# TensorE's step order, and a first-layer bias moved into the second layer's relu

## What was changed

In both passes TensorE's step becomes: transpose the next group's nodes, project, transpose the edges, then load the window numbers and do both halves of `multiply`. In a1 the two bias products of each group are dropped (`bare`), its output is stored without bias, and a2 adds a1's bias in the activation that makes the relu (`owed`).

```diff
@@ weights
+        if "owed" in cv:
+            cv["owed_col"] = pr.sb(pr.ctx, f"{n}_owed", [P, 1])
...
+            for cv in convs:
+                if "owed" in cv:
+                    sp.dma_start(cv["owed_col"][:, :], cv["owed"].rearrange("(p a) -> p a", a=1)).then_inc(s_owed.sem, 16)
+                    sp.wait_ge(s_owed.sem, 16)
@@ narrow_pass, multiply
-                if split:
+                if split and not bare:
                     pe.matmul(halves(s)[:, 2 * u:2 * u + 2, 0, :], pr.two_rows[:, :], cv["bias_row"][:, 0:2, :],
                               start=True, stop=False, skip_group_check=True)
...
-                                  start=(not split and (biased or not norm) and t == 0 and k == 0), stop=False,
+                                  start=(k == 0 and (t == 2 * u if split else t == 0) and (bare or biased or (not split and not norm))), stop=False,
@@ TensorE's step (in wide_pass the same, without "flat is None")
-                if g is not None:
-                    at = places(g)
-                    if not is_last(g) and flat is None:
-                        turn_nodes(g.plus(1))
-                    multiply(g, at, 0)
+                if g is not None and not is_last(g) and flat is None:
+                    turn_nodes(g.plus(1))
                 q = turned_before(g, p)
                 if q is not None:
                     project(q)
                 if p is not None and not is_last(p):
                     turn_edges(p.plus(1))
                 if g is not None:
+                    at = places(g)
+                    multiply(g, at, 0)
                     multiply(g, at, 1)
@@ narrow_pass, edges_full (nodes_full in the same way)
-                act.activation(e_full[:, p.slot(2), :, :].rearrange("p k n -> p (k n)"), e_turned[:, 0:kt * 2 * P],
-                               FUNC).then_inc(s_efull.sem, 1)
+                to, frm = e_full[:, p.slot(2), :, :].rearrange("p k n -> p (k n)"), e_turned[:, 0:kt * 2 * P]
+                if owed is not None:
+                    act.activation(to, frm, FUNC, bias=owed[:, :]).then_inc(s_efull.sem, 1)
+                else:
+                    act.activation(to, frm, FUNC).then_inc(s_efull.sem, 1)
@@ build
-            dict(name="a1", ..., split=True, Wl=a_wl1, Wr=a_wr1, b=a_b1),
+            dict(name="a1", ..., split=True, bare=True, Wl=a_wl1, Wr=a_wr1, b=a_b1),
...
-                 res=x),
+                 owed=a_b1, res=x),
```

More of the change, by code:

```diff
@@ L453, in weights @@
         s_pe, s_out, s_mid = pr.counter("w_turned"), pr.counter("w_done"), pr.counter("w_mid")
+        s_owed = pr.counter("w_owed", 16)
         block = c.enter_context(nc.Block())
@@ L589, in narrow_pass @@
     biased = cv.get("biased", False)
+    bare = cv.get("bare", False)
+    owed = cv.get("owed_col")
     R = 3 if flat is not None else 2
@@ L864, in nodes_full @@
                         wait(act, s_product, g.n(-1))
-                    act.activation(t_full[:, s, k, :], turned[(s * kt + k) % 2][:, :], FUNC).then_inc(s_full.sem, 1)
+                    bank = turned[(s * kt + k) % 2]
+                    if owed is not None:
+                        act.activation(t_full[:, s, k, :], bank[:, :], FUNC, bias=owed[:, :]).then_inc(s_full.sem, 1)
+                    else:
+                        act.activation(t_full[:, s, k, :], bank[:, :], FUNC).then_inc(s_full.sem, 1)
             def to_ring(p):
@@ L1281, in step @@
                     turn_nodes(At(0))
[L1282 to L1286, removed]
+                if g is not None and not is_last(g):
+                    turn_nodes(g.plus(1))
                 q = turned_before(g, p)
@@ L1816, in build @@
         convs = [
-            dict(name="a1", h=x, out=h1, relu=False, w=1, f_out=128, turned=True, flat=x_flat, split=True, Wl=a_wl1, Wr=a_wr1, b=a_b1),
+            dict(name="a1", h=x, out=h1, relu=False, w=1, f_out=128, turned=True, flat=x_flat, split=True, bare=True, Wl=a_wl1, Wr=a_wr1, b=a_b1),
             dict(name="a2", h=h1, out=o1, relu=True, w=1, f_out=128, turned=True, Wl=a_wl2, Wr=a_wr2, b=a_b2,
-                 res=x),
+                 owed=a_b1, res=x),
             dict(name="b1", h=x1, out=g1, relu=False, w=1, f_out=256, turned=False, Wl=b_wl1, Wr=b_wr1, b=b_b1),
```

## What the kernel has to compute

```python
def _sage_conv(x, src, dst, Wl, bl, Wr):
    msg_sum = segment_sum(x[src], dst)
    deg = segment_sum(ones, dst)
    mean = msg_sum / maximum(deg, 1.0)[:, None]
    return mean @ Wl.T + bl + x @ Wr.T
...
h = relu(_sage_conv(x, ..., W1l, b1l, W1r))       # a1
h = _sage_conv(h, ..., W2l, b2l, W2r)             # a2
x = layernorm(x + h)
...
h = relu(_sage_conv(x, ..., W1l, b1, W1r))        # b1, 128 -> 256
h = relu(_sage_conv(h, ..., W2l, b2, W2r))        # b2, 256 -> 256
h = _sage_conv(h, ..., W3l, b3, W3r)              # b3, 256 -> 128
x = layernorm(x + h)
```

## The kernel as it stood

| | |
|---|---|
| median of three runs | 5071.59 us (5070.79 to 5072.54) |
| profiled execution | 5075.33 us, span 5073.3 us |
| TensorE matmul busy | 4771.0 us (94%) |
| VectorE busy | 3561.7 us (70%) |
| ScalarE busy | 2555.8 us (50%) |
| GpSimd busy | 2553.9 us (50%) |
| DMA | 1007.21 MB, mean 199 GB/s |

### One profiled run, no edit

How to read it: one execution, slowest core, us unless ns; L and a number is a source line. 1 busy time by engine, 2 the same in 40 slices (tenths; PEclk the granted TensorE clock), 3 DMA queues, 4 the chain that set the end, 5 groups by cost and what they waited for, 6 DMA issues and landing times. The chain is left out here.

```text
span 5073.3 us, 154819 instructions
## 1 busy us (share of the span) xinstructions
PE 4771.0 (94%) x40438; PEld 4674.4 (92%) x40439; DVE 3561.7 (70%) x10023; ACT 2555.8 (50%) x7254; POOL 2553.9 (50%) x3137
## 2 busy tenths in 40 slices
PE   1788888999998999999899999999999899999999
PEld 0688887999998999999899999999999899999999
DVE  4677776888887999999666666666666455555555
ACT  0344445888885444444333333333333467766666
POOL 1777775556654445454332222332221666666664
PEclk9999999999998999999999999999999999999999
DMA  1577776888886666666555555555555677777776
GB/s 29 149 201 201 201 202 187 238 237 238 237 238 176 207 204 206 205 207 206 178 177 176 178 178 178 177 176 177 178 179 165 199 235 237 237 236 236 234 237 203
DMA packets 1247004, 1007.21 MB, mean 199 GB/s; under 512 B 69844, under 2 KB 1177713, under 8 KB 1246902
## 3 DMA queue, kind: packets, MB, share of 16 engines
q1 hardware_dynamic: 1171190, 825.23, 52.9%
q0 software_dynamic: 75712, 180.66, 12.0%
HBM read 645.48 MB, written 360.13 MB: 198 GB/s over the span
## 5 line engine op out<-in xcount | busy, mean ns | idle before, releaser
L1320 ACT ACTIVATE f_ring_b<-f_e_product_b,t_rec_all 128x256 f32 (+1 forms) x784 | 329.4, 471 | 838.0 <-PE f_e_product_b L1275 838.0
L1247 PE MATMUL f_product_b<-b_r_all,f_t_hi_b 128*128 128x256 f32 x2352 | 725.4, 308 | 0.2 <-DVE f_rows_out_b L1374 0.2
L1251 PE MATMUL f_product_b<-b_r_all,f_t_lo_b 128*128 128x256 f32 x2352 | 663.8, 282 | 0.0
L1249 PE MATMUL f_product_b<-b_r_all,f_t_hi_b 128*128 128x256 f32 x2352 | 662.0, 281 | 0.0
L1178 POOL TENSOR_TENSOR f_held_b<-ones_all 1x1 f32<-1x1 f32 x382 | 73.0, 191 | 1159.2 <-ACT f_e_idx_b L1300 1052.4
L1315 ACT ACTIVATE f_t_hi_b<-f_turned_b 128x512 fp32r<-128x512 f32 x588 | 330.5, 597 | 643.5 <-PE f_turned_b L1219 643.4
L1355 DVE SCALAR_TENSOR_TENSOR f_t_lo_b<-f_turned_b,f_t_hi_b 128x512 fp32r<-128x512 f32 x588 | 387.8, 687 | 365.7 <-ACT f_t_hi_b L1315 365.7
L1254 PE MATMUL f_product_b<-f_ring_b,f_onehot_b 128*128 x3136 | 625.4, 280 | 0.0
L938 DVE TENSOR_TENSOR m_onehot_b<-iota_all,t_win_all 128x512 f32<-128x512 f32 (+1 forms) x392 | 252.1, 644 | 482.7 <-PE m_product_b L814 482.7
L806 PE MATMUL m_product_a<-a_r_all,m_t_full_a 128*128 128x128 f32 x3136 | 587.7, 274 | 0.0
L938 DVE TENSOR_TENSOR m_onehot_a<-iota_all,t_win_all 128x512 fp32r<-128x512 f32 (+3 forms) x784 | 485.0, 619 | 143.9 <-PE m_product_a L814 134.4
(11 more groups left out here) (218 smaller groups left out, 13425.1 us busy)
## 6 DMA issues: line engine op xcount, KB each, us to landing
g<-f_rows_out_b SPq DMA_DIRECT2D x392, 512.0 KB
f_rows_in_b<-g SPq DMA_DIRECT2D x196, 512.0 KB
m_rows_in_b<-g SPq DMA_DIRECT2D x196, 512.0 KB
m_t_full_a<-in_x_flat_dram SPq DMA_DIRECT2D x196, 256.0 KB
h<-m_rows_out_a SPq DMA_DIRECT2D x196, 256.0 KB
m_rows_in_a<-h SPq DMA_DIRECT2D x196, 256.0 KB
m_res_in_a<-in_x_dram SPq DMA_DIRECT2D x196, 256.0 KB
x<-m_rows_out_a SPq DMA_DIRECT2D x196, 256.0 KB
```

The lines of the kernel that those rows point to most:

```text
L1247: pe.matmul(to, t_hi[:, s, k, cols], cv["r2"][:, k, 0, :], start=(t % per == 0 and k == 0), stop=False, skip_group_check=True)
L1249: pe.matmul(to, t_hi[:, s, k, cols], cv["r2"][:, k, 1, :], start=False, stop=False, skip_group_check=True)
L1251: pe.matmul(to, t_lo[:, s, k, cols], cv["r2"][:, k, 0, :], start=False, stop=False, skip_group_check=True)
```

## On the chip

New time over old: 1.0622, so slower.

The changed kernel takes 5388.23 us (median of 8 runs, 5382.44 to 5395.5) against 5072.29 us (8 runs, 5070.79 to 5077.47) before: a ratio of 1.0622, 95% interval 1.061 to 1.0633. That is 316 us more.

The account below looks back on a forecast made before the run. It took GpSimd to set a1's pace after the change and TensorE to be busy all the time in b1. 5072 - 40 (a1) + 40 (b1) + 3 (others) gave about 5075 us, 5045 to 5108 in 8 of 10 cases.

Parts of the forecast that it names:

- a1, forecast 40 us faster: First layer: TensorE alone drops below 3 us a group, GpSimd sets the pace; 0.15 to 0.24 us saved per group.
- The bias products: First layer, TensorE: 74.7 us of idle time stood before these two products per group; dropping them was part of 40 us less.
- b1, forecast 40 us slower: Third layer, wide: about half of a 0.4 us projection stall is lost per group, 0.2 us x 196.
- The stall of the projection behind VectorE's ring slots: Third layer: projection comes 0.23 us too early for the slots, plus 0.1 to 0.25 us for release and weight load.
- the strongest way to slower: Load before first half unhidden after TensorE stalls; b1 loses 0.35 us a group, a1 held at 3.15: 5115 us; slower 0.38.
- a2, forecast within a few microseconds: Second layer: grouped with b2 and b3 as having longer steps or slack, moving only a few microseconds.
- The others have longer steps or slack: Layers a2, b2 and b3: they move a few microseconds, entered in the sum as 3 us more.

## Looking back

### Why the prediction was wrong

The forecast was 5075 us (5045 to 5108), no measurable change; measured were 5388 us.

The main cause of the 316 us is the place of the window numbers' load on TensorE, together with the waits that the new order put just ahead of it. The load takes 0.59 us, and about 1.0 us pass from its start to the first product that needs it. Before, it started while or just before the last products of the previous group went in. Now it stands behind the edge transposes, which wait until another engine has emptied their PSUM bank, and it starts only 0.15 us after that is done: in all of the middle 150 groups of a1, 144 of a2 and 75 of b1, and in none of the two layers that did not lose time. In those groups too little work is left for TensorE to cover the load. With the load alone put back to the head of the step, and the new order kept, the kernel took 5148.62 us: 240 of the 316 us were gone.

- **a1, forecast 40 us faster, measured 168 us slower (632.9 to 800.5 us).** The step that failed was the claim that, with the load moved behind the edge matmuls, TensorE alone would drop below 3 us a group and GpSimd would then set the pace; a group took 4.13 us. The claim put the cost of the load in its new place at nothing. It counted TensorE's work and looked for waits at the products only. It missed that the edge transposes need ScalarE to empty their PSUM bank, and that ScalarE does that behind its copy of the low part of the group just finished. As long as the first half of the products stood between, this cost nothing. In the new order the transposes are held until 0.05 us after ScalarE is done, and the load, behind them, adds its whole price: 0.52 us idle, then 1.09 us from the transposes to the first product. With ScalarE's two operations swapped, and nothing else, a1 took 619.4 us.
- **The bias products.** That removing them is a gain was right, the size was not: alone they gave 15 us in a1, not 40, since GpSimd then stopped a1 at 3.17 us a group (busy or between its gathers for 479 of 500 us). The prediction took 3.03 us, the pace of 99 instructions in 100 us from 200 us on, for its limit; over the layer it did not hold it. Its later pace was read as 3.23 us, where 92 instructions in 100 us give 3.26.
- **b1, forecast 40 us slower, measured 126.** The stall of the projection behind VectorE's ring slots was seen and its size was about right: with the load at the head of the step b1 lost 47 us, and the projection started 0.15 us behind the slots in 125 of 150 groups, within the 0.1 to 0.25 us estimated for release and weight load. The missing term, 79 us, is the load. The prediction named it as the strongest way to slower ("the window load ... is no longer hidden once TensorE has stalled"), but gave b1 0.35 us a group where it lost 0.65, and let a1 gain in that case too; and its terms add to about 5120 us, not the 5115 stated. The load itself was never priced: its start and duration stood in the trace of before (587/592 ns in a1), but outside the busy times. That VectorE's chain is what bares the load there was shown by leaving out most of the columns of its additions, 0.93 us a group: b1 fell from 994.3 to 898.3 us. The load sits behind the edge transposes, which wait for VectorE's low part of the edges; the prediction looked at the ring slots alone.
- **a2, forecast within a few microseconds, measured 42 slower.** 27 us came with the order alone, and 15 more with the bias part, whose bias column makes ScalarE's activations slower by 0.08 to 0.10 us on an engine that was 83% busy. With the load at the head, a2 was 10 us faster than before, bias column and all: here too the load behind the held edge transposes makes the loss.
- **b2, not foreseen, 39 us faster.** There the load leaves the boundary between the last products and the node transposes: those start 0.86 us behind the first of the six last products before (3008.38 to 3009.24) and 0.71 us after (3405.51 to 3406.22), which is 0.15 of the 0.20 us that a group gained. No load is held here. With the load back at the head of the step the layer lost the gain again (1442.9 us, 1390.7 in the changed kernel and 1430.1 before).
- **"The others have longer steps or slack"** was true of b3 only (5 us faster).

### What to carry to other kernels

Before work of an in-order engine is reordered, write down for each operation that moves forward which engine frees its input or output, and what stands ahead of that in the other engine's own order; the lead in the trace before (1.03 us in b1) minus the work moved away (1.26 us) told that the projection would stall. Then ask what stands behind the stalled work and was hidden before. Price the instructions that no busy share counts: here a register load cost about 1 us unless enough work was queued ahead of it, so in this kernel it belongs behind work that waits for nothing, not behind the part that is most likely to be held. When every engine becomes less busy, look for a ring and cut it at its cheapest link: here swapping two ScalarE operations in a1 was worth 181 us.

### What the runs showed of the hardware

- The load's duration is not constant. It took 591 ns (median) in b1 before the change and 920 ns after; with one of VectorE's comparisons moved to the next step it took 1231 ns in median and up to 1798 ns. In b2 before the change, it took 1009 ns, and its end fell within 0.1 us of the end of the last weight load ahead of it in 95% of the middle groups; after the change, in the same layer, 592 ns. That it waits for its turn behind what is queued fits b2, not all of b1.
- The load did not pass matmul work that waited for a semaphore by the kernel's wait calls: in a1 after the change it started 0.10 to 0.15 us behind the start of the held transposes in each of 150 groups, and in b1 never less than 0.15 us after the end of the work that they wait for. Past work that waited for nothing it did run ahead: in b1 it started 0.36 to 1.18 us before the edge transposes did. The Trainium skill, "Perfetto Trace Analysis", section "Sequencer-only Instruction (DRAIN, etc)", says that for such instructions the profile shows the execution and not the wait ahead of it; the trace agrees in that the load's rows in a1 show about 600 ns and nothing of the hold.
- An activation with a per-partition bias column took 0.69 us instead of 0.59 for 128x512, and 0.46 instead of 0.38 for 128x256. The Trainium skill, "ScalarE: Activation LUTs", section "What ACT_TABLE_LOAD costs", gives about 93 ns for each such pointer operand; the trace agrees, with 0.08 to 0.10 us.
